# Layer 1's mask bias in 64-row products, weight loads released by TensorE's progress, and another searched order, in a three-layer attention kernel

**Profiler page.** The page is one execution under the profiler, slowest core; times in us unless marked ns, Lnnn a source line. Parts: engine busy times, 40 slices in busy tenths (PEclk is TensorE's granted clock), DMA queues, the critical chain, the costliest instruction groups (busy, mean ns, idle before and its releaser), DMA issues. The chain is left out here.

```text
span 235.9 us, 3781 instructions; the slowest of 8 cores (230.8 to 235.9 us)
## 1 busy us (share of the span) xinstructions
PE 208.1 (88%) x1507; PEld 135.7 (58%) x1507; DVE 140.7 (60%) x264; ACT 86.4 (37%) x133; POOL 76.8 (33%) x131
## 2 busy tenths in 40 slices
PE   6738959884899999879999999899797979999994
PEld 2513534442579898744754475547364536598993
DVE  3619677872284336769954777819994794743101
ACT  5610134742634321301275207380156408643220
POOL 6134284941397988964000003000300002121000
PEclk9995695999599999999999999999999999999999
DMA  6599705049200406071450000330303000000011
GB/s 129 166 335 271 176 18 181 8 144 267 89 14 17 183 3 178 0 267 46 182 222 6 6 3 24 116 136 6 134 3 139 0 6 3 3 0 0 3 46 44
DMA packets 8945, 21.05 MB, mean 89 GB/s; under 512 B 1212, under 2 KB 1612, under 8 KB 8672
## 3 DMA queue, kind: packets, MB, share of 16 engines
q0 software_dynamic: 2128, 9.12, 13.1%
q1 hardware_dynamic: 5648, 9.84, 12.4%
q10 hardware_dynamic: 1152, 1.85, 2.2%
HBM read 10.45 MB, written 0.52 MB: 47 GB/s over the span
## 5 line engine op out<-in xcount | busy, mean ns | idle before, releaser
L984 DVE TENSOR_REDUCE m_tok<-pair_ps 128x4 f32<-128x1024 f32 x48 | 56.5, 1213 | 13.9 <-PE pair_ps L1278 13.8
L880 ACT ACTIVATE probs<-pair_ps 128x1024 f32<-128x1024 f32 x48 | 46.8, 1023 | 36.4 <-PE pair_ps L1278 36.3
L797 POOL TENSOR_TENSOR res<-y,row 128x256 f32<-128x256 f32 x12 | 8.5, 728 | 95.8 <-DVE y L1039 93.6
L1244 PE MATMUL one_ps<-ff_w,hid 128*128 128x256 f32 x128 | 29.4, 379 | 0.0
L1278 PE MATMUL pair_ps<-k_stack,q_stack 64*128 64x256 f32 x192 | 24.6, 348 | 4.0 <-DMA k_stack<-rows 4.0
L1278 PEld LDWEIGHTS pair_ps<-k_stack,q_stack 64*128 64x128 f32 x192 | 15.6, 206 | 21.3 <-issue 15.5
L1296 PE MATMUL one_ps<-probs,v_ones 128*32 128x256 f32 x384 | 26.9, 406 | 0.0
L1278 PE MATMUL pair_ps<-q_stack,k_stack 64*128 64x256 f32 x192 | 22.9, 340 | 4.6 <-DMA q_stack<-nmT 4.5
L1096 PE MATMUL one_ps<-hT,ff_w 128*128 128x256 f32 x192 | 26.4, 291 | 0.2
L1039 DVE TENSOR_TENSOR y<-one_ps,res 128x512 f32<-128x512 f32 x10 | 6.9, 688 | 31.6 <-PE one_ps L1244 20.9
L1278 PEld LDWEIGHTS pair_ps<-q_stack,k_stack 64*128 64x128 f32 x192 | 15.0, 203 | 18.5 <-issue 15.5
(11 more groups left out here) (99 smaller groups left out, 259.3 us busy)
## 6 DMA issues: line engine op xcount, KB each, us to landing
q_stack<-qT SPq DMA_DIRECT2D x15, 256.0 KB, 2.4
ff_w<-in_ff POOLq DMA_DIRECT2D x4, 512.0 KB, 4.8
ff_w<-in_ff POOLq DMA_DIRECT2D x2, 1024.0 KB, 7.3
k_stack<-ctxT ACTq DMA_DIRECT2D x6, 256.0 KB, 3.9
ff_w<-in_qkv POOLq DMA_DIRECT2D x2, 768.0 KB, 7.9
k_stack<-kT SPq DMA_DIRECT2D x6, 256.0 KB, 2.4
k_stack<-ctxT SPq DMA_DIRECT2D x6, 256.0 KB, 2.5
row<-in_rows POOLq DMA_DIRECT2D x2, 512.0 KB, 10.1
```

The lines of the kernel that those rows point to most:

```text
L797: last = nc.gpsimd.tensor_tensor(res[:, s, t], y[:, s, t], row[:, RI[b]], ALU.add)
L880: nc.scalar.activation(probs[:, UNIT["probs", key], kt].rearrange("p n s -> p (n s)"), pair_ps[:, UNIT["pair", step]].rearrange("p h k s - ...
L984: nc.vector.tensor_reduce(found, pair_ps[:, UNIT["pair", step]], AX.X, ALU.max).then_inc(taken(step).sem, 1)
L1244: mm = nc.tensor.matmul(d[:, t], hid[:, k, P * t:P * t + P], ff2_w[:, l, k], start=(k == t == 0), stop=(k == NF - 1), skip_group_check=True)
```

**Timings so far.**

- time, median of 3 runs: 238.44 us (238.16 to 241.81)
- time of the profiled execution: 237.7 us
- its span on the slowest core, core 4: 235.9 us (cores 230.8 to 235.9)
- TensorE matmul busy: 208.1 us (88%)
- VectorE busy: 140.7 us (60%)
- ScalarE busy: 86.4 us (37%)
- GpSimd busy: 76.8 us (33%)
- mean granted TensorE clock, core 4: 0.949

**Task.**

```
# x, ctx: 16 x 256 x 256; 16 heads of 16; FF = 1024
# layer 0: v, k, q = per-head (16x16) products of ctx, ctx, x
s = where(mask0 == 0, -1e20, q @ k^T) / sqrt(256)        # mask0 per key
x = layernorm(softmax(s) @ v @ w_out + b_out + x)
x = layernorm(relu(x @ w_ff1 + b_ff1) @ w_ff2 + b_ff2 + x)
# layer 1 (self-attention) and layer 2 (cross-attention) of the second block
h = layernorm(x); s = where(mask1, q(h) @ k(h)^T / 4, -inf)   # mask1: 256 x 256, the same for all
x = x + softmax(s) @ v(h) @ wo1 + bo1
h = layernorm(x); x = x + softmax(q(h) @ k(ctx)^T / 4) @ v(ctx) @ wo2 + bo2
out = x + relu(layernorm(x) @ w_ff1 + b1) @ w_ff2 + b2
```

**Patch.**

- In layer 1 each score step's bias is now four 64-row products: an identity half with the bias, and a half-swapped identity (ident_swap) with a copy of the bias whose halves are swapped. The copies are made once by two products and two ScalarE evictions (steps "m1" 2 and 3).
- The table AFTER is gone. Each load on GpSimd's queue is given a start time in BONUS (("at", name)); it waits for the last TensorE step that the schedule has ended by then. Loads that reuse a staging buffer still wait for its reader.
- The scheduler's costs are changed, transfers of all queues share one modelled wire (240 KB per us, 1 us of latency), and BONUS is another table, so the orders of all engines differ.
- Five warmers follow the first product (WARM_NEXT), WARM_SHARE goes from 0.55 to 0.6, and the tile "sides" lies in normal_t instead of its own buffer.

```diff
-WARM_US, WARM_SHARE, WARM_MOST, WARM_FIRST = 0.22, 0.55, 40, 7
+WARM_US, WARM_SHARE, WARM_MOST, WARM_FIRST, WARM_NEXT = 0.22, 0.6, 40, 7, 5
...
-AFTER = {"ctx0": ("stk", 0, 0), "ctx1": ("stk", 0, 0), "w_out": ("stk", 0, 0), "mask1": ("stk", 0, 0), "sides": ("stk", 0, 0),
-         "rows0": ("stk", 0, 1), "x0": ("stk", 0, 1), "x1": ("stk", 0, 1),
-         "ff1_00": ("nm", 0, 0, 0), "ff1_01": ("nm", 0, 0, 0), "ff2_0": ("nm", 0, 0, 1), "rows1": ("pv", 0, 0, 1),
...
+LATENCY_US, KB_PER_US = 1.0, 240.0
+EARLIER = {"qkv1": ("split", "ff1_01", 0, 3), "qkv2": ("split", "qkv1", 0, 5), "ff1_10": ("split", "qkv2", 0, 5),
+           "ff1_11": ("split", "qkv2", 0, 5), "ff2_1": ("split", "ff1_11", 0, 3)}
+BONUS = {('lane', 1): 1324, ..., ('at', 'ctx0'): 27.7, ('at', 'ctx1'): 28.3, ('at', 'x0'): 32.8, ('at', 'x1'): 23.3, ('at', 'w_out'): 16.7, ('at', 'sides'): 1.2, ('at', 'rows0'): 28.9, ('at', 'rows1'): 32.9, ('at', 'rows2'): 120, ('at', 'ff1_00'): 27, ('at', 'ff1_01'): 21.8, ('at', 'ff1_11'): 79.8, ('at', 'ff2_0'): 48.3, ('at', 'ff2_1'): 169.9, ('at', 'qkv1'): 66.1, ('at', 'qkv2'): 109.1, ('at', 'wo'): 28.2}
...
         end = at + us
         free[e] = end
-        done[x] = end + TAIL_US[e] + lands
+        done[x] = end + TAIL_US[e]
+        if kb:
+            wire = max(wire, end) + kb / KB_PER_US
+            done[x] = wire + LATENCY_US
...
+def gate_of(start):
+    before = [x for _, end, x in ORDER["tensor"] if end + TAIL_US["tensor"] <= start]
+    return before[-1] if before else None
+
+GATES = {x[1]: gate_of(start) for start, _, x in ORDER["gpsimd"] if x[0] == "load"}
...
-                        gate = AFTER[l]
...
+                        gate = GATES[l]
+                        if gate:
+                            made = products_of(gate)
+                            if not past("pool", made.sem, made.after(gate)):
+                                pool.wait_ge(made.sem, made.after(gate))
...
+                nc.vector.tensor_copy(ident_swap[:, 0:HROWS], ident[:, HROWS:P])
+                nc.vector.tensor_copy(ident_swap[:, HROWS:P], ident[:, 0:HROWS]).then_inc(ident_ready, 1)
...
+                warm(one_ps[:, 0], WARM_NEXT)
...
+                    elif kind == "m1" and l > 1:
+                        src = bias_qk if l == 2 else bias_kq
...
+                        nc.tensor.matmul(d.rearrange("p a q -> p (a q)"), ident_swap[:], src[:].rearrange("p t k -> p (t k)"),
+                                         start=True, stop=True).then_inc(dense_full.sem, 1)
...
                         if l == 1:
-                            for h in range(HALVES):
-                                nc.tensor.matmul(pair[:, h], ident_bf[:], bias.to_broadcast([P, 2, S]), start=True, stop=False)
+                            if not past("pe", evac(made).sem, evac_count(made)):
+                                pe.wait_ge(evac(made).sem, evac_count(made))
+                            for n, (own, from_) in enumerate(((ident_bf, bias), (ident_swap, swapped))):
+                                for h in range(HALVES):
+                                    r = slice(HROWS * h, HROWS * h + HROWS)
+                                    nc.tensor.matmul(pair[:, h], own[r], from_[r].to_broadcast([HROWS, 2, S]),
+                                                     start=(n == 0), stop=False)
                         for k in range(2):
                             for h in range(HALVES):
                                 r = slice(HROWS * h, HROWS * h + HROWS)
```

More of the change, by code:

```diff
@@ L72 @@
 SIDES = (0, 2, 3, 4)
-WARM_US, WARM_SHARE, WARM_MOST, WARM_FIRST = 0.22, 0.55, 40, 7
+WARM_US, WARM_SHARE, WARM_MOST, WARM_FIRST, WARM_NEXT = 0.22, 0.6, 40, 7, 5
 COST = {
[L79 to L82, removed]
[3 rows of a table removed]
[L86 to L92, removed]
-}
@@ L94 @@
[L94 to L101, removed]
@@ new lines @@
+    ("tensor", "q0"): 1.0, ("tensor", "q"): 1.44, ("tensor", "k"): 1.44, ("tensor", "v"): 1.44, ("tensor", "th"): 0.44,
+    ("tensor", "mx"): 0.33, ("tensor", "ex"): 0.33, ("tensor", "bias"): 0.43, ("tensor", "nm"): 0.22,
+    ("tensor", "pv"): 0.89, ("tensor", "o"): 1.73, ("tensor", "ff1"): 1.44, ("tensor", "ff2"): 1.73,
+    ("tensor", "fold"): 1.75, ("tensor", "m1"): 0.45, ("tensor", "turn"): 0.1,
+    ("tensor", "swap"): 0.22, ("scalar", "swap"): 0.57,
[3 rows of a table added]
+    ("vector", "m1"): 2.4, ("vector", "mk"): 1.05, ("vector", "turn"): 0.13,
@@ new lines @@
+    ("scalar", "ct"): 0.58, ("scalar", "q0"): 0.57, ("scalar", "q"): 0.82, ("scalar", "k"): 0.82, ("scalar", "nm"): 0.34,
+    ("scalar", "ex"): 0.95, ("scalar", "th"): 0.98, ("scalar", "ff1"): 0.82, ("scalar", "fold"): 0.57,
+    ("scalar", "m1"): 0.57, ("scalar", "fill"): 1.87, ("scalar", "dma"): 0.68,
+    ("gpsimd", "lr"): 1.05, ("gpsimd", "rs"): 1.45, ("gpsimd", "rs0"): 3.1, ("gpsimd", "rx"): 1.45, ("gpsimd", "v0"): 0.78,
+    ("gpsimd", "split"): 1.18, ("gpsimd", "load"): 0.58, ("gpsimd", "be"): 0.7, ("gpsimd", "fill"): 2.85,
@@ new lines @@
+    ("sync", "dma"): 0.62,
+}
+TAIL_US = {"tensor": 0.24, "vector": 0.08, "scalar": 0.08, "gpsimd": 0.08, "sync": 0.0}
+HOP = 0.08
+LATENCY_US, KB_PER_US = 1.0, 240.0
+STACK_KB, ROWS_KB, NM_KB, STORE_KB = 256, 32, 16, 256
+LOAD_KB = {"ctx0": 256, "ctx1": 256, "x0": 256, "x1": 256, "w_out": 256, "mask1": 64, "sides": 8,
+           "rows0": 512, "rows1": 512, "rows2": 384, "ff1_00": 512, "ff1_01": 512, "ff1_10": 512, "ff1_11": 512,
+           "ff2_0": 1024, "ff2_1": 1024, "qkv1": 768, "qkv2": 768, "wo": 512}
@@ new lines @@
+WIRE_FREE_AT = 8.6
+FREE_AT = {"tensor": 6.7, "vector": 5.5, "scalar": 5.8, "gpsimd": 4.0, "sync": 2.9}
+LANDS = {("scalar", ("ct", 0, 0)): 6.9, ("tensor", ("q", 0, 0)): 7.0, ("scalar", ("ct", 0, 1)): 8.3,
+         ("tensor", ("q", 0, 1)): 8.9, ("vector", ("mk", 0, 0)): 7.2, ("gpsimd", ("fill", 0, 1)): 4.0}
+EARLIER = {"qkv1": ("split", "ff1_01", 0, 3), "qkv2": ("split", "qkv1", 0, 5), "ff1_10": ("split", "qkv2", 0, 5),
+           "ff1_11": ("split", "qkv2", 0, 5), "ff2_1": ("split", "ff1_11", 0, 3)}
@@ new lines @@
+BONUS = {('lane', 1): 1324, (0, 0): -414, (0, 1): -2211, (1, 0): 539, (1, 1): -1190, (2, 0): -217, (2, 1): -1637, (3, 0): 926, (3, 1): 750, (4, 0): -107, (4, 1): 577, 'be': 270, 'ct': 1971, 'ex': 1472, 'ff1': -532, 'ff2': 2200, 'fill': -1111, 'fold': 1186, 'hl': 644, 'k': -1525, 'ln': 67, 'load': -5, 'lr': 1117, 'ls': 746, 'lz': 3291, 'm1': -1841, 'mk': -357, 'mx': -1426, 'ng': 174, 'nm': 631, 'nz': -2099, 'o': 861, 'pt': -2810, 'pv': -2469, 'q': 275, 'rows': -411, 'rs': -610, 'rx': 1088, 'split': -78, 'stk': 1877, 'store': 343, 'stq': -586, 'th': 1056, 'turn': 3084, 'v': 3136, 'v0': 3928, ('scalar', 'ct'): 2424, ('vector', 'ct'): -273, ('scalar', 'ex'): -2064, ('tensor', 'ex'): 1729, ('scalar', 'ff1'): 2587, ('tensor', 'ff1'): 166, ('tensor', 'ff2'): -3397, ('vector', 'ff2'): -293, ('gpsimd', 'fill'): 1156, ('scalar', 'fill'): -1233, ('scalar', 'fold'): 360, ('tensor', 'fold'): -791, ('scalar', 'k'): 261, ('tensor', 'k'): 152, ('vector', 'k'): -412, ('scalar', 'm1'): 297, ('tensor', 'm1'): 1792, ('vector', 'm1'): -400, ('tensor', 'mx'): 731, ('vector', 'mx'): 83, ('scalar', 'nm'): -303, ('sync', 'nm'): 45, ('tensor', 'nm'): -561, ('tensor', 'o'): -2201, ('vector', 'o'): -580, ('scalar', 'q'): -1267, ('tensor', 'q'): -1582, ('vector', 'q'): 783, ('scalar', 'stk'): -3694, ('sync', 'stk'): -2293, ('scalar', 'th'): -1105, ('tensor', 'th'): -2649, ('tensor', 'turn'): 1161, ('vector', 'turn'): -95, ('tensor', 'v'): 920, ('vector', 'v'): -1120, ('window', 'tensor'): 0.3, ('window', 'vector'): 0, ('window', 'scalar'): 0.1, ('window', 'gpsimd'): 1.5, ('window', 'sync'): 0.3, ('at', 'ctx0'): 27.7, ('at', 'ctx1'): 28.3, ('at', 'x0'): 32.8, ('at', 'x1'): 23.3, ('at', 'w_out'): 16.7, ('at', 'sides'): 1.2, ('at', 'rows0'): 28.9, ('at', 'rows1'): 32.9, ('at', 'rows2'): 120, ('at', 'ff1_00'): 27, ('at', 'ff1_01'): 21.8, ('at', 'ff1_11'): 79.8, ('at', 'ff2_0'): 48.3, ('at', 'ff2_1'): 169.9, ('at', 'qkv1'): 66.1, ('at', 'qkv2'): 109.1, ('at', 'wo'): 28.2}
@@ L118, in __init__, with add @@
         self.ops = {}
-    def add(self, engine, step, kind, needs=(), takes=None, gives=(), lands=0.0, own=0.0):
+    def add(self, engine, step, kind, needs=(), takes=None, gives=(), kb=0, own=0.0):
         kind = kind if (engine, kind) in COST else "dma"
         takes = [takes] if takes and isinstance(takes[0], str) else list(takes or ())
-        self.ops[engine, step] = (COST[engine, kind] + own, list(needs), takes, list(gives), lands)
+        self.ops[engine, step] = (COST[engine, kind] + own, list(needs), takes, list(gives), kb)
 def plan():
@@ L141, in plan @@
             p.add(G, ("split", n, 0, i), "split", [(G, ("load", n, 0))] + before)
[L142 to L145, removed]
+    for n, kb in LOAD_KB.items():
+        first = ([(G, EARLIER[n])] if n in EARLIER else []) + ([(V, ("mk", 0, 0))] if n == "mask1" else [])
+        p.add(G, ("load", n, 0), "load", first, kb=kb)
```

(133 more changed lines are left out.)

1 line of the change is left out of this document (removed), and 9 rows, old and new, of tables (AFTER, COST).

**After the run.** Faster: a run takes 3.1% less time than it did.

The changed kernel takes 230.88 us (median of 4 runs, 230.25 to 231.70) against 238.30 us before. The ratio is 0.969, 95% interval 0.963 to 0.976: faster by 3.1%. Timed again it took 231.39 us, ratio 0.968 (0.963 to 0.972). In some executions the cores of one die show a lower granted clock and longer spans; the ratios leave these executions out, and where a profiled one was of this kind, the cores of the other die are read.

The account below looks back on a forecast made before the run. TensorE was taken to set the pace over most of the span, VectorE in part of layer 1. Sum: 238.4 - 3.5 (bias) - 3 (start) = 232 us, 226 to 239 in 8 of 10 cases; faster by over 2% 0.58.

Parts of the forecast that it names:

- 3.5 us from the bias: Layer 1 score steps: 64-row bias products free 7 us of TensorE time, of which 3.5 us were counted.
- 3 us from the start: Start: TensorE's 8.5 us of waits for the maxima's transfers and k_stack's rows, of which 3 us were counted as gain.
- nothing from the order: All engines' queues: the new order by itself was counted as nothing, with a wide spread.
- TensorE is full in layer 1: Where layer 1's mask bias is added: TensorE busy 14.65 of 15 us, then 20.00 of 20 us.
- the changes between 128 and 64 rows are paid there: Layer 1 score step: changing row size lengthens a score quartet by 0.14 us and the bias part similarly.
- 0.22 us was forecast: Layer 1 score step: from 0.97 us to 0.75 us with 64-row bias halves running two at a time.
- the forecast 7 us: Layer 1: 0.22 us less per score step, over 32 steps, makes 7 us of TensorE time.
- VectorE and waits absorb half: Layer 1: VectorE's limit in the first part and waits further on absorb some, so 3.5 us count.
- the swapped copies lie far from the end and cost nothing: Half-swapped copies: two short products and two evictions added, far from the end; no cost entered in the sum.
- loads released later free the small transfers at the start and give 3 us: Start: small transfers run while weights and tokens come in; later loads leave them free, 3 of 8.5 us.
- The strongest way to no gain: Loads starting 10 to 20 us later land too late, reordered VectorE queue adds waits: about 239 us; slower overall 0.12.
- A better granted clock: Rival from the experiments: added warmers raise the clock; warmers of before would give 232 to 235 us; no chance given.

**Why the prediction was right, and which term was mis-sized.**

The prediction was 232 us and faster; the measured time is 230.88 us, from 238.30. The main cause is the row size of the bias products in layer 1. With the 128-row products put back alone the kernel took 237.53 us, ratio 0.989 instead of 0.968 to 0.969; and with the 64-row products put alone into the old kernel, their copies in a place where TensorE waited, the ratio was 0.986. The rest, 1.1 to 1.7%, comes with the new order, its issue order of transfers and its gates (the waits of weight and token loads for TensorE's progress), which no run tells apart. Gates matter in that order: with none at all the changed kernel took 236.62 us. But the old kernel had gates of its own.

The number is closer than its terms. Forecast were 3.5 us from the bias, 3 us from the start and nothing from the order; the traces (means of the eight cores) have 5.1 us from the bias, 0.2 to 1.5 us ahead of layer 1's first bias and 1.3 us from the order behind it. That a term too small and one too large made up for each other is luck.

- That TensorE is full in layer 1 and that the changes between 128 and 64 rows are paid there: right. A score step fell from 0.97 to 0.69 us from start to start, 0.28 us, where 0.22 us was forecast. It does so only where it follows directly on another score step, 19 times of 32, so TensorE's busy time fell by 6.4 us (119.4 to 113.0 behind the first bias, mean of eight cores), near the forecast 7 us.
- That VectorE and waits absorb half, leaving 3.5 us: mis-sized. They absorb 1.3 us of the 6.4 (TensorE's idle time behind the first bias rose from 9.9 to 11.2 us). The part behind the first bias fell from 129.2 us with the 128-row products to 124.2 us without. On the old order it fell by as much, from 130.5 to 125.6 us with the copies made early and to 125.4 us with them made late; that the whole kernel gained only 3.4 us there isn't due to this part.
- That the swapped copies lie far from the end and cost nothing: right in the new order, where TensorE makes them at 17.9 and 19.5 us, ahead of the first scores. It isn't so everywhere. Made at 44 us on the old order they cost the whole gain (240.83 us), since they pushed a 16 KB write behind 2.3 MB of loads.
- That loads released later free the small transfers at the start and give 3 us: wrong in its cause where it can be read, and too large. TensorE's wait for the mask rows of the stacked keys did go, from 4.0 us to none, but later loads can explain little of it: in the old kernel GpSimd's first load went out at 15.43 us, when 2.5 us of that wait were over. What the traces show in its place is SyncE's order: the rows are written at 8.78 us, ahead of the stacks, not at 12.35 us behind the stacked queries (no run tried that alone). Nor was it a gain by itself: at that place TensorE now waits 2.9 to 3.8 us for VectorE, then come copies and warmers, and the first scores start at 21.3 us, not 16.9. The wait for the maxima's row write fell from 5.0 to 4.0 us in the mean of the eight cores.
- Between these scores and layer 1 the lost time is won back: the first feed-forward product comes 5.8 us earlier (61.66 against 67.44 us), yet layer 1's first bias only 1.1 us earlier (104.44 against 105.55, slowest cores). One more group of 12 projection products, about 1.6 us, lies ahead of that bias, and 17 warmers stand in the last 10 us before it where there were 10. In the mean of the eight cores the first bias starts at 101.7 us in one run, at 102.8 in another and at 103.0 with the warmers of before, against 103.2.
- That the new order by itself is worth nothing: not tried alone. With the 128-row bias the part behind the first bias is 129.2 us against 130.5, so the order brings 1.3 us there; the kernel as a whole gained 1.1%, new gates and warmers included.
- The strongest way to no gain, loads that land too late, didn't come about: no wait of TensorE in the changed kernel's trace ends with a weight load.

A better granted clock was a rival. With the 128-row products put back the mean clocks of the cores were 0.949 to 0.993, against 0.968 to 0.992 in the changed kernel and 0.949 to 0.971 before, and yet that kernel took 237.53 us. With the warmers of before the changed kernel took 230.33 us, so the added warmers aren't the cause either.

**What to carry to other kernels.**

Where a tuned TensorE stage alternates 128-row and 64-row products, recast the odd one into the shape of its neighbours, even at twice the instructions: here 0.28 us for each step that follows on another. Find the small writes that a stage waits for, issue them ahead of larger ones, and hold large loads until these are issued; then read each stage's own length, for a gain in one stage and a loss in another sum to "no difference", as the 64-row bias first did on the old order.

**What the runs showed of the hardware.**

- A 16 KB write issued at 46.11 us, ahead of 2.3 MB of loads, was through in at most 3.1 us; the same write issued 0.4 us behind the last of these loads took 8.0 us, though another engine's queue issued it. The Trainium skill's page "DMA: Bandwidth & Descriptors" (Issuing engines are not separate DMA queues) says that transfers from all issuing engines run on the same 16 DMA engines and interleave; the trace agrees.
- The same program on two cores of one run reached the first layer 1 bias at 97.7 us (mean clock 0.992) and 104.4 us (0.968), and from there took 123.9 and 124.0 us. So the 6.8 us between these two spans arise in the first 105 us, where the granted clock stays at 1.00 on the first core and falls to 0.83 from 10 to 20 us and from 40 to 60 us on the second.
- Pairs of 64-row products of 512 columns in bf16 start 0.22 us apart, two products each. One 128-row product of 512 columns takes as long to the next start (four warmers in 1.03 us, one in 0.39 us, so 0.21 us each). So both halves of the array work at once.
- A step of two 128-row and four 64-row products took 0.97 us from start to start, the same columns all in 64-row products 0.69 us: 0.28 us for the two changes of row size.
